# A decoder kernel: an extra early maximum over partitions, a last batch in halves, and a few operations moved to other engines or places

**Trace summary.** One profiled execution on the slowest core, in us unless ns is written; L12 is line 12 of the kernel. 1 busy time (PEld: TensorE's weight loads), 2 busy tenths in 40 slices (PEclk: granted clock), 3 DMA queues, 4 the chain that ended last, 5 costly groups with the idle time before them and its releaser, 6 DMA issues.

```text
span 406.2 us, 8552 instructions
## 1 busy us (share of the span) xinstructions
PE 248.4 (61%) x2851; PEld 194.0 (48%) x2851; DVE 277.3 (68%) x1308; ACT 162.4 (40%) x306; POOL 194.5 (48%) x267
## 2 busy tenths in 40 slices
PE   2556677568476526999057749678766953864331
PEld 1334455446355315898024638557655842753001
DVE  1267896777472387511276499999999999347686
ACT  2113465446354203432025636637555561131450
POOL 6005678779497017776134257457545633112002
PEclk9999999999999999999656565666587675555556
DMA  8623255521101102543300000000000000000001
GB/s 241 171 85 92 72 190 194 167 75 31 45 27 29 43 9 63 153 147 117 123 0 1 2 2 2 1 2 2 0 0 0 0 1 0 0 2 1 0 0 52
DMA packets 21491, 21.74 MB, mean 54 GB/s; under 512 B 4687, under 2 KB 16569, under 8 KB 21331
## 3 DMA queue, kind: packets, MB, share of 16 engines
q1 hardware_dynamic: 20435, 19.44, 16.2%
q0 software_dynamic: 1024, 1.89, 1.6%
HBM read 14.64 MB, written 6.90 MB: 53 GB/s over the span
## 4 chain that ended last, share of the span: by engine, by line
DVE 41%; PE 28%; DMA 13%; issue 8%; ACT 5%; POOL 2%; SPq 2%; DVEq 0%; POOLq 0%; ACTq 0%
DVE hT L1757 13%; DVE best L1755 10%; DMA q_dram<-low_q 5%; PE bank L934 4%; DMA qT<-q_dram 3%; DVE max L1442 3%; PE bank L947 3%; PE bank L731 3%; PE bank L770 3%; DMA wa<-pack_a 2%; PE bank L979 2%; SPq L432 1%; PE bank L892 1%; DVE h_max L1866 1%; PE bank L818 1%
## 5 line engine op out<-in xcount | busy, mean ns | idle before, releaser
L1442 DVE TENSOR_REDUCE max<-bank 128x4 bf16<-128x512 f32 (+1 forms) x64 | 34.6, 585 | 19.7 <-PE bank L777 19.5
L528 POOL TENSOR_TENSOR parts_all<-probs_all 128x512 bf16<-128x512 f32 (+1 forms) x32 | 32.6, 1037 | 30.6 <-ACT probs_all L1187 30.1
L1757 DVE MATCH_REPLACE8 hT<-best,hT 128x96 f32<-128x96 f32 x192 | 44.0, 241 | 0.0
L770 PE MATMUL bank<-qT,kT 32*128 32x128 bf16 (+1 forms) x256 | 20.1, 306 | 29.1 <-DVE max L1442 17.7
L528 POOL TENSOR_TENSOR parts_all<-probs_odd 128x512 bf16<-128x512 f32 (+1 forms) x32 | 32.5, 1037 | 9.7 <-ACT probs_odd L1187 9.6
L1755 DVE MAX8 best<-hT 128x8 f32<-128x96 f32 x192 | 33.0, 243 | 0.1
L1042 PE MATMUL bank<-wa,kept 128*96 128x128 f32 x64 | 13.4, 378 | 31.6 <-DVE kept L1767 31.6
L579 POOL TENSOR_TENSOR rstd<-var,neg_half 128x4 f32<-128x4 f32 x8 | 8.2, 1028 | 49.4 <-DVE var L1675 49.4
L770 PEld LDWEIGHTS bank<-qT,kT 32*128 32x128 bf16 (+1 forms) x256 | 12.6, 146 | 35.9 <-issue 29.6
L1187 ACT ACTIVATE probs_odd<-bank 128x512 f32<-128x512 f32 (+1 forms) x32 | 17.3, 590 | 30.2 <-PE bank L770 30.2
L1051 PE MATMUL bank<-vw,hid 96*32 96x17 f32 x512 | 24.3, 216 | 5.5 <-ACT hid L1325 5.5
(11 more groups left out here) (315 smaller groups left out, 769.4 us busy)
## 6 DMA issues: line engine op xcount, KB each, us to landing
w_in<-w SPq DMA_DIRECT2D x16, 256.0 KB, 3.1
qT<-q_dram SPq DMA_DIRECT2D x8, 256.0 KB, 2.7
wb<-pack_b SPq DMA_DIRECT2D x1, 1405.5 KB, 6.0
q_dram<-high_q SPq DMA_DIRECT2D x16, 64.0 KB
kT<-k_dram SPq DMA_DIRECT2D x4, 256.0 KB, 2.9
y_dram<-x3T_all SPq DMA_DIRECT2D x2, 512.0 KB, 5.2
xb_dram<-x_all SPq DMA_DIRECT2D x16, 64.0 KB, 1.6
got_all<-y_dram SPq DMA_DIRECT2D x2, 512.0 KB, 4.3
```

The lines of the kernel that those rows point to most:

```text
L528: g.tensor_tensor(p_low[p][j][0:job.K], probs[p][j][0:job.K], p_high[p][j][0:job.K], ALU.subtract).then_inc(S("probs_ready"), 1)
L770: last = mm(bank[2 + j % 2][0:e.K, gi * T:(gi + 1) * T], e.kT(ep)[rows, gi, :], e.qT(ep)[rows, gi, :], start=True, stop=True)
L1442: v.tensor_reduce(maxes[p][:, :, 32 * j + MAXROW], bank[j % 2][:, 0:G * job.K].rearrange("q (g k) -> q g k", g=G), AX.X, ALU.max).then_inc ...
L1757: step = v.match_replace(work[p][:, i, :], best[p][:, r, i, :], src[:, i, :], TAKEN)
```

**Starting point.**

| what | value |
|---|---|
| median of 3 runs | 407.45 us (405.97 to 407.74) |
| the profiled execution, own time | 408.39 us |
| its span | 406.2 us |
| busy: PE / DVE / ACT / POOL | 248.4 / 277.3 / 162.4 / 194.5 us |
| share of the chain that ended last: DVE / PE / DMA / issue / ACT / POOL | 41 / 28 / 13 / 8 / 5 / 2% |
| granted TensorE clock, mean of the span | 0.796 of full speed |

**Task.**

```python
# windowed attention, per head; metric comes from a small network on the mean of q
sig = qflat.mean(axis=1) + qflat[:, ::8].mean(axis=1) * 0.5
hidden = jax.nn.gelu(sig @ mn_w1 + mn_b1, approximate=False)
metric = jax.nn.softplus(base_metric[None] + 0.1 * mod)      # mod = hidden @ mn_w2 + mn_b2
dist = jnp.sqrt((diff * diff * metric).sum(-1) + 1e-08)
neg, loc = jax.lax.top_k(-dist, 32)
infl = jnp.exp(neg); infl = infl / (infl.sum(-1, keepdims=True) + 1e-08)
context = jnp.einsum('btk,btkd->btd', infl, nv) + gate * 0.1 * (qhat @ Hm)
outs.append(q_h * context)
...
out = out_sparse @ decoder                                    # then + x3, layernorm -> x4

# plain cross-attention, then + x4, layernorm -> x5
scores = jnp.einsum('bld,bvd->blv', hidden_states, visual_hidden_state)
probs = jax.nn.softmax(scores, axis=-1)
return jnp.einsum('blv,bvd->bld', probs, visual_hidden_state)

# feed-forward part: each of its two products takes activations quantised by ONE step for the whole tensor
def quant_act_uint8(x):
    s = jnp.maximum(jnp.max(x), EPS) / 255.0
    return jnp.clip(jnp.round(x / s), 0.0, 255.0) * s, s
def quant_linear(x, w, b):
    xq, s_in = quant_act_uint8(x)
    wq, s_w = quant_weight_int8_perchannel(w)
    bq = quant_bias_int32(b, s_in, s_w)                       # rounded in steps of s_in * s_w
    return jnp.einsum('btd,fd->btf', xq, wq) + bq
```

**Change tried.**

- GpSimd runs the reduction of the dummy tile twice, once after its first fills at the start of the kernel and once after the power of the second half of x4. It no longer runs it just before the first real reduction.
- The last batch of the windowed attention selects, turns and multiplies its weights by halves (`last_batch`). Its last two elementwise operations are on VectorE (`last_result`) and no longer on GpSimd.
- The decoder product of batches 4 and 5 is issued ahead of the last batch's context.
- The layernorm of x5's first half is applied before the sums of the second half. The row maximum of x5 is taken by halves (`x5_top`) and the two are joined.
- The five steps of the second bias (`b_q[1]`) go from VectorE to GpSimd, with a power of -1 for the reciprocal.
- `key_half(1)` comes after the coefficients of the queries, on both engines.
- Some semaphores are merged: the two attention chains count on `step`, and the row maxima of the hidden layer too.

```diff
@@ -117,6 +117,7 @@
         half = sb("half", [P, B])
         neg_round = sb("neg_round", [P, 1])
         woken = sb("woken", [P, 1])
+        x5_top = sb("x5_top", [P, 2])
         neg_one = sb("neg_one", [P, B])
         tiny = sb("tiny", [P, 1])
         x3T_all = sb("x3T_all", [P, TOK])
@@ -514,6 +515,12 @@
             g.memset(xb_all, 0.0).then_inc(S("pool_consts"), 1)
             g.memset(neg_round[:], -ROUND).then_inc(S("pool_consts"), 1)
 
+            def wake():
+                g.partition_all_reduce(woken[:], tiny[:], P, bass.bass_isa.ReduceOp.max).then_inc(S("a_top_ready0"), 1)
+
+            pool.wait_ge(S("pool_consts"), 6)
+            wake()
+
             def power(job):
 
                 pool.wait_ge(S("ln_var"), 2 * (job.i + 1))
@@ -614,6 +621,7 @@
             pool.wait_ge(S("k_half"), 1)
             fetch_keys(0, 0)
             fetch_keys(0, 1)
+            pool.wait_ge(S("q_coef_ready"), 2)
             key_half(1)
             pool.wait_ge(S("square_rows"), 4)
             pool.wait_ge(S("k_half"), 2)
@@ -683,16 +691,27 @@
             hebbian(PAIRS - 1, 1)
             result(PAIRS - 1, 0)
             power4("x4", halves=(0,))
-            result(PAIRS - 1, 1)
             power4("x4", halves=(1,))
+            pool.wait_ge(S("a_top_ready0"), 1)
+            wake()
             power4("x5")
 
-            g.partition_all_reduce(woken[:], tiny[:], P, bass.bass_isa.ReduceOp.max).then_inc(S("a_top_ready0"), 1)
-            pool.wait_ge(S("a_top_ready0"), 1)
+            pool.wait_ge(S("a_top_ready0"), 2)
             for i in (0, 1):
                 pool.wait_ge(S(f"a_max_ready{i}"), 1)
                 g.partition_all_reduce(a_top[i][:], a_max[i][:], P, bass.bass_isa.ReduceOp.max
                                        ).then_inc(S(f"a_top_ready{i}"), 1)
+
+            def link(instruction, i):
+                instruction.then_inc(S("bias_step"), 1)
+                pool.wait_ge(S("bias_step"), i)
+
+            pool.wait_ge(S("h_rec_ready"), 1)
+            link(g.tensor_scalar(o_step[1][:], w_step[:, FC:FC + 1], a_step[1][:], None, ALU.mult), 1)
+            link(g.tensor_tensor(b_rec[1][:], o_step[1][:], neg_one[:, 0:1], ALU.pow), 2)
+            link(g.tensor_tensor(b_div[1][:], W("b2f"), b_rec[1][:], ALU.mult), 3)
+            link(g.tensor_scalar(b_int[1][:], b_div[1][:], ROUND, ROUND, ALU.add, ALU.subtract), 4)
+            g.tensor_tensor(b_q[1][:], b_int[1][:], o_step[1][:], ALU.mult).then_inc(S("ff_coef_ready"), 1)
             power4("final")
 
 
@@ -1034,18 +1053,22 @@
                     if q % 2:
                         last.then_inc(S("win_scores"), 1)
 
-            def window_context(u, p, first=False):
+            def window_context(u, p, first=False, last_batch=False):
                 b = u * 2 + p
-                pe.wait_ge(S("kept_ready"), b + 1)
                 for h in (0, 1):
+                    if last_batch or h == 0:
+                        pe.wait_ge(S("kept_ready"), b + 1 + h)
                     for i in range(4):
                         last = pe.transpose(bank[3 + h][0:SEEN, i * P:(i + 1) * P], kept[p][:, 4 * h + i, :], ident)
                     last.then_inc(S("kept_turned"), 1)
-                pe.wait_ge(S("keptT_ready"), b * 2 + 2)
+                if not last_batch:
+                    pe.wait_ge(S("keptT_ready"), b * 2 + 2)
                 if not first:
                     pe.wait_ge(S("context_ready"), b)
 
                 for q in range(4):
+                    if last_batch and q % 2 == 0:
+                        pe.wait_ge(S("keptT_ready"), b * 2 + 1 + q // 2)
                     for h in range(NH):
                         gi, j = h // 4, h % 4
                         last = mm(bank[5][32 * q:32 * q + 32, h * (HE + 1):(h + 1) * (HE + 1)],
@@ -1076,13 +1099,14 @@
 
 
 
-            def decode(h):
-                pe.wait_ge(S("sparse_copied"), 2 * h + 2)
-                for i in range(4):
+            def decode(h, batches, pairs):
+                pe.wait_ge(S("sparse_copied"), pairs)
+                for i in batches:
                     b = 4 * h + i
                     last = mm(bank[h][:, i * D:(i + 1) * D], sparseT_all[:, b * T:(b + 1) * T], W("decoder"),
                               start=True, stop=True)
-                last.then_inc(S("decoded"), 1)
+                if batches[-1] == 3:
+                    last.then_inc(S("decoded"), 1)
 
             def plain_scores(h):
                 pe.wait_ge(S("wide_copied"), WIDE_TURNS["x4"] + h)
@@ -1108,11 +1132,13 @@
 
 
             pe.wait_ge(S("v_kept"), B)
-            decode(0)
-            window_context(PAIRS - 1, 1)
+            decode(0, (0, 1, 2, 3), 2)
+            pe.wait_ge(S("score_ready"), 2 * B)
+            decode(1, (0, 1), PAIRS - 1)
+            window_context(PAIRS - 1, 1, last_batch=True)
             turn_x4(0)
             turn_sparse(PAIRS - 1)
-            decode(1)
+            decode(1, (2, 3), PAIRS)
             pe.wait_ge(S("c_loaded"), 16)
             plain_scores(0)
             turn_x4(1)
@@ -1541,7 +1567,7 @@
                               A(WEIGHT["cross"][what]).rearrange("d (h r) -> d h r", r=32)[:, :, 0:HD]
                               ).then_inc(S("cross_narrow"), 1)
             dve.wait_ge(S("pool_consts"), 16)
-            chain = {"self": Steps("self_step"), "cross": Steps("cross_step")}
+            chain = {"self": steps, "cross": steps}
             stages(stage)
 
             dve.wait_ge(S("wb_loaded"), 16)
@@ -1722,8 +1748,7 @@
             steps.wait()
             steps.link(v.scalar_tensor_tensor(sum_both[:], sum_eighth[:], 0.5 * 8, sum_all[:], ALU.mult, ALU.add))
             v.tensor_scalar(sig[:], sum_both[:], 1.0 / T, None, ALU.mult).then_inc(S("sig_ready"), 1)
-            steps.add(v.scalar_tensor_tensor(pre[:], W("mn_b2"), 0.1, W("base_metric"), ALU.mult, ALU.add))
-            key_half(1)
+            steps.link(v.scalar_tensor_tensor(pre[:], W("mn_b2"), 0.1, W("base_metric"), ALU.mult, ALU.add))
             dve.wait_ge(S("mn_mod"), 1)
             mod = bank[1][:, 0:G2 * B].rearrange("p (g b) -> p g b", g=G2)
             steps.link(v.scalar_tensor_tensor(zm[:], mod, 0.1,
@@ -1735,9 +1760,10 @@
             steps.link(v.tensor_tensor(metric[:], zpos[:], zln[:], ALU.add))
             v.tensor_scalar(q_scale[:], metric[:], two_key[:], None, ALU.mult).then_inc(S("q_coef_ready"), 1)
             v.tensor_scalar(q_bias[:], metric[:], neg_square[:], None, ALU.mult).then_inc(S("q_coef_ready"), 1)
+            key_half(1)
             chain = Steps("win_step", 4)
 
-            def weights(u, p, meanwhile=None):
+            def weights(u, p, meanwhile=None, last_batch=False):
 
                 n = u * 2 + (p + 1)
 
@@ -1764,8 +1790,9 @@
                         meanwhile()
                 dve.wait_ge(S("infl_ready"), n)
                 dve.wait_ge(S("sorted"), u * 128 + (p * 64 + 64))
-                v.scalar_tensor_tensor(kept[p][:], work[p], 1.5 * MASKED, infl[p], ALU.is_le, ALU.mult
-                                       ).then_inc(S("kept_ready"), 1)
+                for tiles in ((slice(0, NTILE // 2), slice(NTILE // 2, NTILE)) if last_batch else (slice(0, NTILE),)):
+                    v.scalar_tensor_tensor(kept[p][:, tiles], work[p][:, tiles], 1.5 * MASKED, infl[p][:, tiles],
+                                           ALU.is_le, ALU.mult).then_inc(S("kept_ready"), 1)
 
             def contexts(u, p):
                 n = u * 2 + (p + 1)
@@ -1783,8 +1810,14 @@
             with dve.Fori(0, PAIRS - 1) as t:
                 weights(t, 1, meanwhile=lambda: contexts(t, 0))
                 weights(t + 1, 0, meanwhile=lambda: contexts(t, 1))
-            weights(PAIRS - 1, 1, meanwhile=lambda: contexts(PAIRS - 1, 0))
-
+            weights(PAIRS - 1, 1, meanwhile=lambda: contexts(PAIRS - 1, 0), last_batch=True)
+
+
+            def last_result():
+                dve.wait_ge(S("context_ready"), B)
+                dve.wait_ge(S("heb_out_ready"), B)
+                steps.link(v.tensor_tensor(both[1][:], context[1][:], heb_out[1][:], ALU.add))
+                v.tensor_tensor(sparse[1][:], both[1][:], q_tok[1][:], ALU.mult).then_inc(S("sparse_ready"), 1)
 
             def four(tensor, h):
                 return tensor[:, QUADS[h], :]
@@ -1814,38 +1847,45 @@
                 steps.wait()
                 layernorm4_stats(h, lambda b: y5[:, b, :])
 
+            def x5_apply(h):
+                layernorm4_apply("x5", h, lambda b: y5[:, b, :], lambda b: x5_all[:, b, :])
+
+            def x5_max(h):
+                dve.wait_ge(S("x5_ready"), 4 * h + 4)
+                steps.add(v.tensor_reduce(x5_top[:, h:h + 1], four(x5_all, h).rearrange("p b d -> p (b d)"), AX.X, ALU.max))
+
             decoder_stats(0)
             decoder_norm(0)
             contexts(PAIRS - 1, 1)
+            last_result()
             decoder_stats(1)
             plain_maxima(0)
             decoder_norm(1)
```

(39 more changed lines are left out.)

**Outcome.** Slower: a run takes 1.6% more time than it did.

The changed kernel takes 411.73 us, the median of 4 runs (409.39 to 414.7); the kernel before takes 406.71 us on the same chip (4 runs, 405.01 to 407.74). The ratio is 1.0159, with a 95% interval from 1.0104 to 1.0215. The change makes the kernel slower, by 1 to 2%. The profiled execution of the changed kernel took 413.24 us, and its span is 411.4 us, against 406.2 us.

What follows compares the result with a forecast made beforehand. The prediction took no single engine as the bound, but dependent steps handing over, with VectorE's and TensorE's order as the path. It summed 0.9 + 1.2 + 0.5 + 1.0 + 3.0 - 0.5 = 6.1 us, so 401.3 us, range 399.5 to 404.3.

Steps and rivals of the forecast that it cites:

- The sum ahead of the windowed attention: Ahead of the windowed attention: moving GpSimd's products from beside the sum feeding the small network gives back about 0.9 us.
- Halving the last batch: Last attention batch: halving the 0.96 us selection lets transposes, ScalarE copies and context products overlap, gaining about 1.2 us.
- The result on VectorE: Last batch of the windowed attention: its result made on VectorE saves, by estimate, 0.5 us.
- the early decoding: Decoding around the last batch: half of its 2.07 us is done earlier, gaining 1.0 us.
- Applying x5's first half early: Layernorm of x5: applying the first half before the second batch's sums costs about 1.0 us.
- the shorter last maximum: Row maximum of x5: early work on the first half returns 0.4 us by a shorter last maximum.
- The preparation for the reduction: Ahead of the first real maximum over partitions: GpSimd's 5.76 us of issue, started earlier in a gap, gains 3.7 us.
- The bias on GpSimd: Output bias: frees 1.0 us of VectorE, but ScalarE's addition waits and small GpSimd operations may stretch; likeliest loss 0.5 us.
- The strongest way to slower: Both real reductions pay 5.76 us, the bias comes 2 us late, 0.9 kept: 412 us; chance of slower 0.03.

**Why the prediction was wrong.**

The prediction said 401.3 us, from 399.5 to 404.3, and 0.93 for faster. The kernel went to 411.73 us, with a ratio of 1.0159 (1.0104 to 1.0215), so it moved the other way.

**The main cause.** GpSimd pays idle time whenever it changes between its reduction over partitions and its ordinary operations, in both directions. Near the end of the kernel, stepping from ordinary work to a reduction took 5.7 to 6.3 us of idle issue in every trace, and stepping back 6.7 to 7.6 us wherever the next input was ready by then. What the engine does in that time is not shown. The change adds two steps back to the path. Moving the second output bias from VectorE to GpSimd, right behind the second real reduction, cost 5.1 us in the trace, and 5.8 us when it was done in the kernel before (410.88 against 405.06 us), with nothing else of the change but a merged semaphore. The second reduction of a dummy tile, set between the powers of -0.5 for the layernorms of x4 and x5, cost 4.0 us in the trace and 3.7 us in the medians (406.5 us with it and 402.76 us without, the bias being on VectorE in both). With both undone the kernel took 402.76 us against 405.06 us before, ratio 0.9977 (0.9933 to 1.002).

The Trainium skill, in "GPSIMD Engine Reference", section "Instruction dispatch", says that the first call to a freshly loaded kernel pays an instruction-memory load of about 6 us that no profile instruction shows. The length of the idle stretches ahead of reductions agrees with it (5.93 us ahead of the first real one), and so does that no instruction fills them. But here they come at every change of kind and not at a first call alone, and no run shows that they are such loads.

Step by step:

- *The sum ahead of the windowed attention gets 0.9 us back once the products of the squared keys are out of its way.* Right: it took 1.12 us and takes 0.17 us, and the stretch from the last row sum to the coefficients shrank from 6.71 to 5.54 us. The moved products end before the first scores arrive. The sum was long only where it ran beside GpSimd's product. With the bias alone moved, the product met the next VectorE operation instead, of 128x2 elements: that one took 1.23 us, against 0.15 us in the kernel before, and the sum 0.17 us. The Trainium skill, in "GPSIMD Engine Reference", section "Key points", says that GpSimd shares its SBUF interfaces with VectorE, with contention for VectorE instructions in a 2-port mode or with two inputs from SBUF. The trace agrees that the two disturb each other; which of the two conditions was met no run shows.
- *Halving the last batch gains 1.2 us.* Right. From the start of the selection to the start of the last context operation it took 349.54 - 342.39 = 7.15 us and takes 346.17 - 340.18 = 5.99 us.
- *The result on VectorE gains 0.5 us, the early decoding 1.0 us.* Nearly: from that context operation to the turning of the result it took 1.41 us and takes 1.00 us; from there to the addition of x3 it took 3.27 us and takes 2.42 us. Together 1.3 us and not 1.5 us.
- *Applying x5's first half early costs 1.0 us.* Right: from the first variance to the second it was 4.03 us, and it is 5.00 us with the second dummy out. The predicted 0.4 us from the shorter last maximum doesn't arrive, as the real reduction waits for GpSimd's preparation, which starts when the last power ends, and not for the maximum. What comes back instead is 0.3 us, because no dummy runs between that preparation and the real reduction: from the last power to the real reduction it was 378.46 - 371.19 = 7.27 us and is 378.50 - 371.55 = 6.95 us.
- *The preparation for the reduction can be paid ahead, in a gap, for 3.7 us.* This is the step that failed. Two preparations were read as one. The profile before showed 5.76 us of issue ahead of the dummy, and the prediction took it for the cost of a first use. But a dummy that is followed by a power is undone by it: the first real reduction still idled 5.93 us and began at 378.50 us, and in the kernel before at 378.46 us. On top, the power waited 4.04 us for the way back. The kernel had gained 4.6 us by the variance of x5's first half (366.91 - 362.28), and the 4.7 us lost from there to the floor of the first maximum used all of it up.
- *The bias on GpSimd costs 0.5 us net, by stretching beside VectorE.* This step failed too. The sign was right, the size (5.1 us) and the reason were not: the wait ahead of the bias was put at nothing. The five operations together took 1.9 us, against 1.0 us on VectorE; 6.65 us of issue went ahead of them. The kernel before held the sign of it, hidden: its final power also followed a reduction, but 11.02 us later, so that its preparation was over when its input came. The prediction counted no way back at all.
- *The strongest way to slower, 412 us: preparation is needed again after each other use of GpSimd, so both real reductions pay, and the bias comes 2 us late.* Half of the mechanism was right, and the time is close to the measured 411.73 us by luck. The second real reduction has no ordinary work ahead of it and starts 0.1 us after its input, so it pays nothing; the bias comes 5.1 us late and not 2; and the 4.0 us behind the second dummy are not in it. The way had a chance of 0.03.

TensorE's clock is not the cause, though this profile's mean fell from 0.796 to 0.671. Of 23 runs of the kernel before on one chip, 8 ran at a mean near 0.80 and 15 near 0.66; their medians are 404.86 and 404.66 us. Undoing the two GpSimd steps with the clock still low in its profile (0.675) gave a span of 400.7 us.

What stays open: whether the rest of the change, with both losses undone, is faster. The stretches that it touches say about 3 us (1.2 and 2.4 us gained, 1.0 us lost, 0.4 us gained for the dummy that ran just ahead of the real reduction), the medians 2.3 us, and the interval of the ratio contains 1. What the merged semaphores do by themselves is open too. The effect of the first dummy, at 14 us, was not tried by itself; GpSimd is idle there until 34.91 us.

**What to carry to other kernels.**

Count how often GpSimd alternates between reductions over partitions and ordinary operations, and keep the reductions in one block: an operation of 0.26 us between two of them brought 6.98 and 6.04 us of idle time on GpSimd. A warm-up call saved nothing in any run here: an ordinary operation behind it undoes it, and without it the preparation starts by itself when the last ordinary operation ends, before the real input is there. An instruction that starts promptly after a long idle time says nothing of what it would cost without it: look for how long the engine had been idle (11.02 us ahead of the final power in the kernel before) before taking a step for free.

**What the runs showed of the hardware.**

- The preparation doesn't wait for the input of the instruction that needs it. The first real reduction of the changed kernel began 5.93 us after the last power ended, though its input came only 2.1 us after that end, and the final power starts 0.1 us after its variance where GpSimd has idled 7.57 us or more. So idle time ahead of a step hides it. Ahead of the first dummy, at 14 us of the kernel, it took 7.0 to 7.5 us in the four traces that have this dummy.
- The granted clock of TensorE fell to half (0.50, which is 1.2 GHz of 2.4) at about 62.5 us in one execution and not in another, with almost the same work ahead of it. Busy times by stretch of the changed kernel (us; PE, PEld, DVE, ACT, POOL busy with counts; granted clock; DMA share; GB/s):

```profile
40.00:60.00 20.00, 15.39 (x254) 11.02 (x253) 17.65 (x41) 11.13 (x23) 14.28 (x16) 1.00 0.40 129
60.00:80.00 20.00, 12.72 (x222) 9.25 (x222) 14.56 (x38) 9.93 (x21) 15.68 (x19) 0.56 0.58 186
80.00:100.00 20.00, 15.59 (x259) 11.79 (x258) 14.83 (x38) 11.63 (x25) 17.35 (x20) 0.50 0.26 64
```

  and of the kernel before:

```profile
40.00:60.00 20.00, 15.18 (x254) 10.86 (x251) 17.62 (x43) 11.13 (x23) 14.10 (x16) 1.00 0.42 129
60.00:80.00 20.00, 12.10 (x219) 8.85 (x220) 13.73 (x35) 9.25 (x20) 15.22 (x19) 1.00 0.55 172
80.00:100.00 20.00, 15.97 (x260) 12.12 (x260) 14.34 (x38) 12.27 (x26) 16.76 (x19) 1.00 0.28 68
```

  TensorE had been busy 15.39 of the 20 us up to 60 us in the one and 15.18 us in the other, where the clock stayed, and 2.33 and 2.34 us from 57 to 62 us. The numbers of matmuls in the two stretches behind it are alike at half the clock and at the full one (222 and 259 against 219 and 260), so this part of the kernel was not slower for it.
